# A fused attention and feed-forward layer: stack loads divided by slots, with a second semaphore, and a new order of the loads around them

### What does this kernel compute?

```python
# x: (32, 512, 256), 16 heads of 16 channels
n = layernorm(x)
q, k, v = rope(n @ Wq.T), rope(n @ Wk.T), n @ Wv.T        # split into heads
att = softmax(q k^T / sqrt(16));  x = x + (att v) @ Wu.T + bu
n = layernorm(x);  p = n shifted by one token
xr, xk = mu_r * n + (1 - mu_r) * p, mu_k * n + (1 - mu_k) * p
x = x + sigmoid(xr @ W_r.T) * (relu(xk @ W_k.T) ** 2 @ W_v.T)
```

### What was edited?

In each step the stack loads are no longer divided into copies (two of the three first, the third later) but into slots: the first call loads all copies of slots 0 to 3, the second those of slots 4 to 7, with half as many elements per transfer and eight transfers in each call. The second call counts on a semaphore of its own, `stack2_in`, which TensorE waits for at the 33rd of the 64 score tiles; at the first it waits for `stack_in` alone. The third group's maxima are moved right behind the first call, x follows them, and the residual comes behind the first attention move. A wait on constants is added ahead of the first loads, because the pieces of the first call now include rows that are set up once at the start.

```diff
                     if go == 0:
                         sp.wait_ge(parts_out, s.count(32, 32))
...
-                    n = 1 - par
+                    n, slots = 1 - par, slice(go * PAIRS // 2, (go + 1) * PAIRS // 2)
                     for half in range(2):
-                        row, cols = 64 * half, slice(half * PAIRS * T, (half + 1) * PAIRS * T)
...
-                        if go == 0:
-                            pieces = ((q_st[n], row, 2 * D, twice), (k_st[n], row, 2 * D, both))
-                        else:
-                            pieces = ((q_st[n], row + 2 * D, D, src_q[D:2 * D]), (k_st[n], row + 2 * D, D, src_k[0:D]))
...
+                        row, at = 64 * half, (2 * half + go) * PAIRS // 2 * T
+                        src_q, src_k = [scratch[n, t][:, at:at + PAIRS // 2 * T] for t in range(2)]
...
+                        for dst, at, count, src in ((q_st[n], row, 2 * D, twice), (k_st[n], row, 2 * D, both),
+                                                    (q_st[n], row + 2 * D, D, src_q[D:2 * D]),
+                                                    (k_st[n], row + 2 * D, D, src_k[0:D])):
+                            sp.dma_start(dst[at:at + count, slots, :].bitcast(F32).rearrange("p h t -> p (h t)"),
+                                         src).then_inc((stack_in, stack2_in)[go], 16)
...
                 load_stacks(0)
+                move_max(b, 2)
                 load_x()
-                load_residual()
-                move_max(b, 2)
                 load_stacks(1)
                 move_attn(b, 0)
+                load_residual()
                 move_max(b, 3)
...
+                    if n == SCORES // 2:
+                        pe.wait_ge(stack2_in, s.count(128, 128))
```

More of the change, by code:

```diff
@@ L152, in layer_kernel @@
         wT_ready, w_hi_done, wT_done = sem("wT_ready"), sem("w_hi_done"), sem("wT_done")
-        x_in, xres_in, parts_out, stack_in = sem("x_in"), sem("xres_in"), sem("parts_out"), sem("stack_in")
+        x_in, xres_in, parts_out, stack_in, stack2_in = sem("x_in"), sem("xres_in"), sem("parts_out"), sem("stack_in"), sem("stack2_in")
         mrow_in, attn_in, out_stored = sem("mrow_in"), sem("attn_in"), sem("out_stored")
@@ L283, in load_stacks @@
                         return
+                    if b.i is None and b.add <= 0:
+                        sp.wait_ge(const_ok, 7)
                     if go == 0:
@@ L289, in load_stacks @@
                             sp.wait_ge(st_ready, b.plus(-1).count(SCORES, SCORES))
-                    n = 1 - par
+                    n, slots = 1 - par, slice(go * PAIRS // 2, (go + 1) * PAIRS // 2)
                     for half in range(2):
-                        row, cols = 64 * half, slice(half * PAIRS * T, (half + 1) * PAIRS * T)
-                        src_q, src_k = scratch[n, 0][:, cols], scratch[n, 1][:, cols]
-                        twice = bass.AP(src_q.tensor, src_q.offset, [[H * T, D], [0, 2], [1, PAIRS * T]])
-                        both = bass.AP(src_k.tensor, src_k.offset, [[H * T, D], [D * H * T, 2], [1, PAIRS * T]])
-                        if go == 0:
-                            pieces = ((q_st[n], row, 2 * D, twice), (k_st[n], row, 2 * D, both))
-                        else:
-                            pieces = ((q_st[n], row + 2 * D, D, src_q[D:2 * D]), (k_st[n], row + 2 * D, D, src_k[0:D]))
-                        for dst, at, count, src in pieces:
-                            sp.dma_start(dst[at:at + count, :, :].bitcast(F32).rearrange("p h t -> p (h t)"),
-                                         src).then_inc(stack_in, 16)
+                        row, at = 64 * half, (2 * half + go) * PAIRS // 2 * T
+                        src_q, src_k = [scratch[n, t][:, at:at + PAIRS // 2 * T] for t in range(2)]
+                        twice = bass.AP(src_q.tensor, src_q.offset, [[H * T, D], [0, 2], [1, PAIRS // 2 * T]])
+                        both = bass.AP(src_k.tensor, src_k.offset, [[H * T, D], [D * H * T, 2], [1, PAIRS // 2 * T]])
+                        for dst, at, count, src in ((q_st[n], row, 2 * D, twice), (k_st[n], row, 2 * D, both),
[3 more added lines that the diff above has]
+                                         src).then_inc((stack_in, stack2_in)[go], 16)
                 def move_attn(s, g):
@@ L350, in store_parts @@
                             sp.wait_ge(stack_in, s.plus(-2).count(128, 128))
+                            sp.wait_ge(stack2_in, s.plus(-2).count(128, 128))
                         sp.dma_start(scratch[half, t].rearrange("(k r i) (h c) -> (i h) (k r) c", k=2, r=2, h=H),
```

### What did one profiled run look like?

One profiled execution on the slowest core, in us unless ns is written; L12 is line 12 of the kernel. 1 busy time (PEld: TensorE's weight loads), 2 busy tenths in 40 slices (PEclk: granted clock), 3 DMA queues, 4 the chain that ended last, 5 costly groups with the idle time before them and its releaser, 6 DMA issues.

```text
span 2745.0 us, 47864 instructions
## 1 busy us (share of the span) xinstructions
PE 2331.0 (85%) x13084; PEld 1225.9 (45%) x13084; DVE 2020.2 (74%) x3982; ACT 1648.1 (60%) x3073; POOL 1390.9 (51%) x1184
## 2 busy tenths in 40 slices
PE   4889888889888898888889888898888889888895
PEld 3344444444444444444445444444444444444443
DVE  4677777787777787777777777787777778777772
ACT  2466666566666566665666666566666666666553
POOL 4335654455654455654455654455654455655224
PEclk7689998999989899999999899899998999999887
DMA  5432344432344432344432344432344432344400
GB/s 136 95 91 64 78 92 106 109 98 65 78 91 107 110 95 62 84 91 107 109 100 67 74 92 107 110 95 66 80 92 107 109 100 70 71 91 99 99 25 22
DMA packets 123319, 243.07 MB, mean 89 GB/s; under 512 B 20752, under 2 KB 75664, under 8 KB 116880
## 3 DMA queue, kind: packets, MB, share of 16 engines
q1 hardware_dynamic: 123024, 239.55, 37.9%
HBM read 136.71 MB, written 83.89 MB: 80 GB/s over the span
## 4 chain that ended last, share of the span: by engine, by line
PE 51%; DMA 20%; DVE 10%; issue 9%; SPq 7%; ACT 2%; DVEq 1%; POOL 0%; ACTq 0%; POOLq 0%
PE d_ps L954 21%; DMA k_st<-parts_scratch 15%; PE st_ps L894 13%; PE pv_ps L924 9%; PE s_ps L910 7%; DMA q_st<-mparts 5%; SPq L325 5%; DVE mx L692 4%; SPq L301 1%; DVE xrT L791 1%; ACT parts L584 1%; ACT probs L651 1%; DVE ynT L718 1%; PE d_ps L940 1%; DVE y L740 1%
## 5 line engine op out<-in xcount | busy, mean ns | idle before, releaser
L692 DVE TENSOR_REDUCE mx<-s_ps 128x1 f32<-128x512 f32 x2048 | 1340.5, 679 | 633.8 <-PE s_ps L910 628.5
L651 ACT ACTIVATE probs<-st_ps 128x512 f32<-128x512 f32 x2048 | 1155.1, 596 | 983.9 <-PE st_ps L894 973.6
L894 PE MATMUL st_ps<-q_st,k_st 50*128 50x512 f32 x2048 | 844.5, 479 | 272.3 <-DMA q_st<-mparts 225.9
L910 PE MATMUL s_ps<-k_st,q_st 48*128 48x512 f32 x2048 | 880.7, 499 | 90.5 <-DVE mx L692 48.9
L894 PEld LDWEIGHTS st_ps<-q_st,k_st 50*128 50x128 f32 x2048 | 345.3, 198 | 794.4 <-ACT probs L651 320.9
L924 PE MATMUL pv_ps<-probs,v_ext 128*32 128x512 f32 x4096 | 572.0, 632 | 0.0
L910 PEld LDWEIGHTS s_ps<-k_st,q_st 48*128 48x128 f32 x2048 | 356.9, 198 | 177.9 <-DVE mx L692 111.3
L472 POOL TENSOR_TENSOR rs<-ve,mhalf 128x2 f32<-128x2 f32 x128 | 89.6, 700 | 437.1 <-DVE mean L760 437.1
L464 POOL TENSOR_TENSOR f_lo<-yn,f_hi 128x512 fp32r<-128x512 f32 x128 | 164.0, 1292 | 222.0 <-ACT f_hi L619 222.0
L457 POOL TENSOR_TENSOR f_lo<-attnT,f_hi 128x512 fp32r<-128x512 f32 x64 | 87.0, 1359 | 198.9 <-ACT f_hi L607 198.9
L434 POOL TENSOR_TENSOR parts<-parts 128x1024 fp32r<-128x1024 f32 x62 | 147.4, 2378 | 65.1 <-ACT parts L584 65.1
(11 more groups left out here) (118 smaller groups left out, 4024.0 us busy)
## 6 DMA issues: line engine op xcount, KB each, us to landing
parts_scratch<-parts SPq DMA_DIRECT2D x64, 1024.0 KB, 5.1
q_st<-parts_scratch SPq DMA_DIRECT2D x64, 512.0 KB, 7.3
k_st<-parts_scratch SPq DMA_DIRECT2D x64, 512.0 KB, 9.2
xn<-in_L_attn_x_dram SPq DMA_DIRECT2D x32, 512.0 KB, 11.6
q_st<-parts_scratch SPq DMA_DIRECT2D x64, 256.0 KB, 12.6
k_st<-parts_scratch SPq DMA_DIRECT2D x64, 256.0 KB, 14.1
y<-in_L_attn_x_dram SPq DMA_DIRECT2D x32, 512.0 KB, 14.6
attnT<-attn SPq DMA_DIRECT2D x512, 32.0 KB, 2.0
```

The lines of the kernel that those rows point to most:

```text
L651: nc.scalar.activation(probs[:, u % SLOTS, j, :], st_ps[:, n % 2, :], ACT.Exp, scale=float(D) ** -0.5).then_inc(exp_done, 1)
L692: nc.vector.tensor_reduce(mx[:, col:col + 1], s_ps[:, n % 2, :], AX.X, ALU.max).then_inc(max_done, 1)
L894: nc.tensor.matmul(st_ps[:, n % 2, :], k_st[par][row:row + SROWS + MROWS, slot, c * P:(c + 1) * P], q_st[par][row:row + SROWS + MROWS, slo ...
L910: nc.tensor.matmul(s_ps[:, n % 2, :], q_st[at][row:row + SROWS, slot, qc * P:(qc + 1) * P], k_st[at][row:row + SROWS, slot, :], start=True ...
```

### What were the times without the change?

| what | value |
|---|---|
| time, median of 3 runs | 2743.91 us (2730.71 to 2745.52) |
| profiled execution: its own time, span of its trace | 2746.84 us, 2745.0 us |
| busy share: PE, VectorE, ScalarE, GpSimd | 85%, 74%, 60%, 51% |
| mean granted TensorE clock | 0.898 |
| DMA queue q1 | 239.55 MB, 37.9% of 16 engines |
| landing after issue, median: stack pieces of 512 KB (q, k) | 7.3, 9.2 us |
| the same, stack pieces of 256 KB (q, k) | 12.6, 14.1 us |
| the same, x, residual (512 KB each) | 11.6, 14.6 us |

### What did the forecast say?

The prediction took TensorE to bound this stretch, stalled by waits for the third head group's row maxima. Its sum, 2744 - 190 - 15 - 60 + 15, is 2494, called 2490 us, between 2410 and 2600.

### What happened to the run time?

New time over old: 0.897, so faster.

The changed kernel takes 2455.88 us (median of 4 runs, 2454.61 to 2461.03), where the kernel before, timed beside it, takes 2739.67 us (2730.71 to 2745.52). The ratio is 0.897, with a 95% interval of 0.8939 to 0.9001: 10.3% faster.

A forecast was written before the change was run, and what follows sets the result against it.

The forecast's parts named there:

- wait on the maxima: TensorE's waits for the third head group's row maxima, 225.9 us over the span: 190 us taken back.
- wait on the stack loads: TensorE's waits for the stack loads, 41.5 us over the span: about 15 us taken back.
- slow clock after the stalls: TensorE's 5 us at half speed after the stall: about 2 us in each of some 30 steps, 60 us gained.
- new waits at the faster pace: Waits uncovered on GpSimd and on x: 15 us set against the gain, an estimate.
- The bytes ahead: On SyncE's queue, 1.5 MB instead of about 3 MB ahead of the maxima, which then land close to 1352 us.
- The way to slower: x late for VectorE's layer-norm statistics, fourth group's maxima stuck: two 6 us stalls, about 2830 us; slower by over 0.5%: 0.04.

### Why was the prediction right, and what it sized wrongly?

The forecast was 2490 us, in a range of 2410 to 2600 us; the measurement is 2456 us. **The main cause:** TensorE stands still for far less time at unit 8 of each step, waiting for the row maxima of the third head group, because 1.5 MB instead of 3 MB lie ahead of them on SyncE's queue. Its wait on them fell from 225.9 to 47.2 us. The dose shows it: with the residual's 0.5 MB moved back ahead of the maxima and nothing else changed, the wait rose to 93.7 us and the time to 2532 us; with x and the residual ahead, to 176.2 us and 2629 us (on a chip where the kernel before took 2752 us). A part of that dose is not bytes: with more to issue first, SyncE comes to the maxima on average 0.25 and 0.99 us a step after VectorE has finished them, some 7 of the 46.5 us and some 31 of the 129.0 us added. In the kernels before and after the change it does so within 0.03 us, so between these two that plays no part. **The condition:** the second semaphore, which lets the first half of the plain scores start on half of the stack.

The sum of the forecast, term by term, from the two traces (span 2745.0 to 2452.9 us, 292.1 us less):

| term | forecast (us) | measured (us) |
|---|---|---|
| wait on the maxima | -190 | 47.2 - 225.9 = -178.7 |
| wait on the stack loads | -15 | 7.0 - 41.5 = -34.5 |
| slow clock after the stalls, as PE busy time | -60 | 2258.4 - 2331.0 = -72.6 |
| new waits at the faster pace | +15 | -6.3, the rest of the span |

- **The bytes ahead, right.** The forecast took 218 GB/s from the window before the stall and put the landing of the maxima close to the time when TensorE runs out of work, 11 us after the first stack piece is issued. In the traced step after, they landed 13.4 us after it, and TensorE waits 2.0 us for them instead of 8.9 us.
- **The clock, right.** In the step before, TensorE ran at a granted 0.50 for 5 us after its 9 us stall, which was read as about 2 us lost a step. The same 13084 matmuls take 72.6 us less busy time after the change. That this is clock rests on the granted means (0.898 and 0.952) and on four variants of the two kernels, with which the busy time of all six rises in the order in which the mean clock falls, up to 2356.8 us at 0.890; no run held the clock apart from the waits.
- **The stack loads, mis-sized and misunderstood.** The forecast booked the second semaphore as a gain of 15 us, from a wait of 41.5 us that "should go too". The measured gain is 34.5 us, of which 9.9 us come from the start of the kernel (16.9 to 7.0 us), where the forecast saw none, and 24.6 us from the 24 other waits, which are all gone. But the semaphore's worth is not in that row. With the new order alone in the kernel before, the wait on the stacks rose from 41.5 to 182.6 us and the time did not gain (2757 us against 2752 us). With everything changed but TensorE waiting for the whole stack at its first plain score, the kernel took 2769 us. So the step that failed is the pricing of this part by the wait that the old trace showed: putting the maxima ahead delays the late pieces, and without the semaphore the stall returns in full, one unit later. The total came out because the change holds both parts: the author's estimate for the order alone, made from the same kind of sum, was 2550 to 2610 us and missed.
- **New waits, too high.** The 15 us that the forecast set aside for waits on GpSimd and on x did not come. VectorE's wait on x went from 18.1 to 16.1 us, and TensorE's waits on GpSimd are 10.3, 7.2 and 1.4 us after the change, all in the last 250 us, where the pipeline drains, against 10.7, 7.0 and 0.6 us before.
- **The way to slower, not seen.** The forecast's strongest rival had x land too late for VectorE and the fourth group's maxima stuck behind stacks and residual. x is issued some 5 us later in the step but lands 5.9 us after its issue instead of 11.6 us, so it arrives as early as before, some 14 us after the first stack piece. The fourth group's maxima do not turn into the new stall: the longest wait on any maxima is 2.2 us.

The Trainium skill's page "DMA: Bandwidth & Descriptors" (Queues, rings and completion order) says that on each DMA engine the descriptors of a queue are consumed in ring order. The traces agree: in the kernel before, the last piece of the maxima landed 13.00 us after its issue behind 3 MB, and 1.76 us after it in another group of the same step with little ahead; after the change, 6.13 us after it behind 1.5 MB.

What is left of the wait on the maxima, 47.2 us, was not attacked: issuing them ahead of all stack pieces was not tried. It would have its price: VectorE finishes the maxima only about 5 us after the first stack piece is issued now, so the stacks would have to start later by that much.

### What carries over to other kernels?

On a queue that serves in order, sort transfers by when their readers need them, and look at every reader of what is moved back: taking one transfer ahead of 3 MB only hands the delay to the next deadline unless that reader can start on a part. A semaphore that counts several transfers is due when the last lands, so in this case dividing the load paid only once the division followed the order of use and each part had its own count. A wait row of the old trace prices what a wait costs now, not what it will cost once another wait is gone; the cheap check is to do each half of such a change alone.

### What did the runs show of the hardware that was not expected?

- Halving the rows of the stack transfers raised the packets of the run from 123319 to 133559 at the same bytes. The engine time of the queue rose from 37.9% of 2745.0 us (1040 us) to 44.3% of 2452.9 us (1087 us), but the rows are not the only reason: with the old rows in the new order it is 39.0% of 2753.5 us (1074 us), and with the new rows in the old order 40.4% of 2623.5 us (1060 us). Why the order raises it, and whether any of it lay on the path, stays open.
- A short hole can be followed by a slow stretch too: after a wait of 2.0 us for the maxima the granted clock averaged 0.66 over the next 5 us, and 0.66 over the window from 1240 to 1250 us, which holds a hole of 2.3 us that the profile puts down to nothing but issue. Holes put down to nothing but issue come 12 times (27.5 us, and 27.7 us before the change), as often as a loop of 13 passes turns back; that the loop makes them is an inference. After a wait of 1.5 us for the maxima, in the next step, the clock stayed at 1.00.
- The median landing time of a group of transfers says little of the last of them: 8.1 us was the median of all small pieces of k after the change, early and late, where the last piece of the traced step took 11.2 us, and 12.55 us in the run that waited for it.
